# A fused conditional residual kernel: unrolled tile loop, row-half hidden product, LoRA B factors loaded in halves

**Profile.** How to read it: one execution, slowest core, us unless ns; L and a number is a source line. 1 busy time by engine, 2 the same in 40 slices (tenths; PEclk the granted TensorE clock), 3 DMA queues, 4 the chain that set the end, 5 groups by cost and what they waited for, 6 DMA issues and landing times.

```text
span 1058.9 us, 23118 instructions
## 1 busy us (share of the span) xinstructions
PE 994.0 (94%) x8532; PEld 753.9 (71%) x8532; DVE 569.3 (54%) x1260; ACT 311.9 (29%) x541; POOL 304.6 (29%) x547
## 2 busy tenths in 40 slices
PE   1579989999999899999999999989999999999998
PEld 1447856868686776858687786858687686868694
DVE  5678864636364454626464464636455363646443
ACT  3455642322222322312232232312232232222211
POOL 2221225150514215150422415150331515051020
PEclk9999999999999999999999999999999999999999
DMA  9750413030302103030200203030020303030000
GB/s 207 257 180 1 161 36 105 4 105 2 108 2 69 41 4 105 4 106 1 89 20 16 94 4 105 2 108 1 27 81 4 107 4 105 1 108 2 12 21 20
DMA packets 28145, 64.27 MB, mean 61 GB/s; under 512 B 5893, under 2 KB 9166, under 8 KB 28046
## 3 DMA queue, kind: packets, MB, share of 16 engines
q1 hardware_dynamic: 20350, 34.47, 10.3%
q0 software_dynamic: 7168, 28.32, 8.0%
q10 hardware_dynamic: 528, 0.00, 0.0%
HBM read 50.98 MB, written 11.80 MB: 59 GB/s over the span
## 4 chain that ended last, share of the span: by engine, by line
PE 88%; issue 5%; DVE 3%; ACT 1%; POOL 1%; DMA 1%; POOLq 0%; SPq 0%; ACTq 0%; DVEq 0%
PE gu_ps L1332 42%; PE d_ps L1353 22%; PE gu_ps L1343 7%; PE h_ps L1264 5%; PE o_ps L1276 3%; PE o_ps L1387 2%; PE h_ps L1305 1%; PE d_ps L1358 1%; PE o_ps L1388 1%; PE d_ps L1249 1%; PE h_ps L1306 1%; PE h_ps L1315 1%; DMA x<-in_x 1%; PE x_ps L1289 1%; PE h_ps L1289 1%
## 5 line engine op out<-in xcount | busy, mean ns | idle before, releaser
L1332 PE MATMUL gu_ps<-xT,w_gu 128*128 128x256 f16 x4224 | 521.3, 273 | 0.3 <-issue 0.2
L1332 PEld LDWEIGHTS gu_ps<-xT,w_gu 128*128 128x128 f16 x4224 | 400.1, 98 | 65.2 <-issue 19.7
L1353 PE MATMUL d_ps<-dn,act_t 128*128 128x512 f16 x1056 | 238.4, 379 | 2.2 <-ACT act_t L755 2.2
L747 ACT ACTIVATE th<-gu_ps,u_gu 128x256 f32<-128x256 f32 x176 | 81.5, 471 | 381.6 <-PE gu_ps L1343 381.5
L1353 PEld LDWEIGHTS d_ps<-dn,act_t 128*128 128x128 f16 x1056 | 101.4, 98 | 116.7 <-issue 2.4
L1059 DVE SCALAR_TENSOR_TENSOR silu<-th,gu_ps 128x256 f32<-128x256 f32 x176 | 73.8, 419 | 201.8 <-ACT th L747 201.8
L1343 PE MATMUL gu_ps<-tT,b_gu 128*128 128x128 f16 x1408 | 136.9, 219 | 12.6 <-issue 11.2
L1343 PEld LDWEIGHTS gu_ps<-tT,b_gu 128*128 128x128 f16 x1408 | 108.4, 98 | 21.7 <-issue 12.0
L1062 DVE SCALAR_TENSOR_TENSOR act<-gu_ps,u_gu,silu 128x256 f32<-128x256 f32 x176 | 85.2, 484 | 6.2
L571 POOL PARTITION_ALL_REDUCE a_max<-a_max x16 | 5.6, 351 | 263.6 <-DVE a_max L1068 263.6
L1100 DVE SCALAR_TENSOR_TENSOR o_tile<-d_ps,a_exp,x 128x512 f32<-128x512 f32 x32 | 24.0, 751 | 102.3 <-PE d_ps L1358 102.3
(11 more groups left out here) (193 smaller groups left out, 962.6 us busy)
## 6 DMA issues: line engine op xcount, KB each, us to landing
x<-in_x SPq DMA_DIRECT2D x32, 256.0 KB, 4.2
out<-o_tile SPq DMA_DIRECT2D x32, 256.0 KB, 2.0
b_up_tab<-bg_out SPq DMA_DIRECT2D x8, 352.0 KB, 3.2
wgu_st<-in_L_cond_W_down SPq DMA_DIRECT2D x2, 1376.0 KB, 7.7
wgu_st<-in_L_cond_W_gate SPq DMA_DIRECT2D x1, 2560.0 KB, 14.2
wgu_st<-in_L_cond_W_up SPq DMA_DIRECT2D x1, 2560.0 KB, 13.8
dn<-in_L_cond_A_down SPq DMA_DIRECT2D x1, 1376.0 KB, 6.6
w_gu<-in_L_cond_B_gate SPq DMA_DIRECT2D x1, 1280.0 KB
```

The source lines that it names most:

```text
L747: nc.scalar.activation(th[:, (t.par + c) % 2, :], gu_ps[(t.par + c) % 2][:, 0, :], ACT.Tanh, scale=u_gu[t.par][:, 0:1].bitcast(F32)).then_ ...
L1332: nc.tensor.matmul(bank[:, g, :], w_gu[:, h, i, cols_f], xT[t.par][:, j, h, :], start=h + k == 0, stop=False)
L1353: nc.tensor.matmul(d_ps[s][:, :], act_t[:, i, c, s * P:(s + 1) * P], w_dn[:, c, j, :], start=first and k == 0, stop=False)
```

**Starting point.**

| | before |
|---|---|
| median of 3 runs | 1060.87 us (1060.04 to 1062.96) |
| the profiled execution | 1060.64 us |
| its span | 1058.9 us |
| TensorE busy | 994.0 us, 94% of the span |
| VectorE busy | 569.3 us, 54% |
| ScalarE busy | 311.9 us, 29% |
| GpSimd busy | 304.6 us, 29% |
| chain that ended last | PE 88%, issue 5%, DVE 3% |

**Reference program.**

```python
# first layer, by batch: channels c masked, W and b of the batch's session
h = einsum('bct,bch->bht', x * cmask, W_sess[sess]) + b_sess[sess]
h = gelu(h)                                        # 64 hidden
x = x + (einsum('bht,hs->bst', h, W2) + b2) * tmask
# second layer, row by row of 512; lora_add adds 0.5 * B[a] (A[a] x) of the batch's adapter a
gate = lora_add(x @ W_gate.T, x, A_gate, B_gate)
up   = lora_add(x @ W_up.T,   x, A_up,   B_up)
act  = silu(gate) * up
x = x + lora_add(act @ W_down.T, act, A_down, B_down)
```

**Modification.**

- The loop over pairs of tiles is written out, so that all tile numbers are constants.
- `hidden` uses for each half of its output only the 64 rows of the weights and of x that are not zero in it. The two halves, which go to two PSUM banks, alternate.
- At the start the A factors are loaded ahead of the B factors, and each B factor in two halves of 8 adapters, each with its own semaphore, reduction and permutation.
- The first tile's block-diagonal weights are made by ScalarE and VectorE (`weight_blocks`, `w_in_lo`) and no longer by GpSimd. Its first layer goes ahead of the transposes of the B factors.
- The matmuls on constants (`keep_warm`) move: three go, five come behind the first `lora_t`, on another bank.

The diff, without the longer arrays and the call sites that only change their arguments:

```diff
@@ -252,7 +252,7 @@
 
         s_small = sem("small_loaded")
         s_ids = sem("ids_loaded")
-        s_ld = {k: sem(f"{k}_loaded") for k in ("ag", "bg0", "bg1", "wg", "wu", "ad", "bd", "wd0", "wd1")}
+        s_ld = {k: sem(f"{k}_loaded") for k in ("ag", "bg00", "bg01", "bg10", "bg11", "wg", "wu", "ad", "bd", "wd0", "wd1")}
         s_iota = sem("iotas_ready")
         s_zero = {k: sem(f"{k}_padding_zeroed") for k in ("w", "bg", "ad", "wd")}
         s_perm = {k: sem(f"{k}_permuted") for k in ("bg0", "bg1", "bd")}
...
@@ -381,13 +381,11 @@
 
         ACT_CHUNKS = [slice(c, min(c + 2, FC)) for c in range(0, FC, 2)]
 
-        def over_tiles(eng, step):
+        def over_tiles(step):
 
 
             last = TILES // 2 - 1
-            step(Tile(0, 0), True, True)
-            step(Tile(0, 1), True, True)
-            with eng.Fori(1, last) as pair:
+            for pair in range(last):
                 for par in range(2):
                     step(Tile(pair, par), True, True)
             step(Tile(last, 0), True, False)
...
@@ -414,12 +412,14 @@
             for b in range(2):
                 sp.dma_start(b_sess2[:, b * HID:(b + 1) * HID], b_sess).then_inc(s_ids, 16)
 
+            for k, a in enumerate((A_gate, A_up)):
+                sp.dma_start(ag_st[k], a.rearrange("l (h a) r f -> (l a r) h f", h=HALF_AR)).then_inc(s_ld["ag"], 16)
             for g, b in enumerate((B_gate, B_up)):
                 blocks = b.rearrange("l a (p f) r -> p (l a) (f r)", p=NFB).rearrange("p a (f r) -> p a f r", r=RANK)
-                for rows in (slice(0, NFB_EVEN), slice(NFB_EVEN, NFB)):
-                    sp.dma_start(bg_st[g][rows], blocks[rows]).then_inc(s_ld[f"bg{g}"], 16)
-            for k, a in enumerate((A_gate, A_up)):
-                sp.dma_start(ag_st[k], a.rearrange("l (h a) r f -> (l a r) h f", h=HALF_AR)).then_inc(s_ld["ag"], 16)
+                for h in range(2):
+                    half = slice(h * ADAPTERS // 2, (h + 1) * ADAPTERS // 2)
+                    for rows in (slice(0, NFB_EVEN), slice(NFB_EVEN, NFB)):
+                        sp.dma_start(bg_st[g][rows, half], blocks[rows, half]).then_inc(s_ld[f"bg{g}{h}"], 16)
             for s in range(SPT):
                 load_x(Tile(0, 0), s)
             for k in range(2):
...
@@ -575,9 +575,8 @@
             READIED_FIRST = 4
             first = Tile(0, 0)
             pool.wait_ge(s_tab, 1)
-            for t in (first, first.next()):
-                stage_cols(t)
-                gather_w_sess(t)
+            stage_cols(first)
+            gather_w_sess(first)
 
             def all_squares(at, end):
 
...
@@ -586,7 +585,8 @@
 
             pool.wait_ge(s_sq_dve, 1)
             all_squares(SQ_A, SQ_W)
-            block_diagonal(first)
+            stage_cols(first.next())
+            gather_w_sess(first.next())
 
             pool.wait_ge(s_phi, G_A)
             pool.wait_ge(s_plo, G_A)
...
@@ -698,6 +698,16 @@
                 src = wd_st[:, 2 * k:2 * k + 2, 0:F]
                 square_sum(SQ_DW + k, src, junk_as(junk[1], src))
 
+            def weight_blocks(t, s):
+
+                sc.wait_ge(ws_loaded[t.par], 16 * SPT)
+                sc.wait_ge(cols_ready, t.n + 1)
+                for dst in (w_blk[s], first_block_parts(t, s)[1][:, 0, :, :]):
+                    for b in range(BPS):
+                        mask = cols[t.par][:, s, C_WMASK + b:C_WMASK + b + 1]
+                        blk = nc.scalar.activation(dst[:, b, :], w_sess_g[t.par][s][:, :], ACT.Copy, scale=mask)
+                    blk.then_inc(wblk_ready, 1)
+
             def split_x(t, s):
 
                 q = SPT * t.n + s
...
@@ -770,18 +780,24 @@
             first = Tile(0, 0)
 
             for g in range(2):
-                sc.wait_ge(s_ld[f"bg{g}"], 32)
-                nc.scalar.activation(bg_perm[g].rearrange("p f (a r) -> p a f r", r=RANK), bg_st[g], ACT.Copy
-                                     ).then_inc(s_perm[f"bg{g}"], 1)
+                for h in range(2):
+                    half = slice(h * ADAPTERS // 2, (h + 1) * ADAPTERS // 2)
+                    sc.wait_ge(s_ld[f"bg{g}{h}"], 32)
+                    nc.scalar.activation(bg_perm[g].rearrange("p f (a r) -> p a f r", r=RANK)[:, half], bg_st[g][:, half], ACT.Copy
+                                         ).then_inc(s_perm[f"bg{g}"], 1)
             split_x(first, 0)
-            hi_parts(0, G_A + 8)
+            for s in range(SPT):
+                weight_blocks(first, s)
+            hi_parts(0, G_A)
             hidden(first, 0)
             split_x(first, 1)
-            hi_parts(G_A + 8, G_A + 12)
+            hi_parts(G_A, G_A + 4)
             sc.wait_ge(s_small, 16 * (2 + BPS))
             first_out(first, 0)
             hidden(first, 1)
-            hi_parts(G_A + 12, G_AB)
+            hi_parts(G_A + 4, G_A + 8)
+            first_out(first, 1)
+            hi_parts(G_A + 8, G_AB)
 
 
             def squares_w_gate(k):
...
@@ -790,16 +806,15 @@
 
             sc.wait_ge(s_ld["wg"], 32)
             squares_w_gate(0)
-            first_out(first, 1)
             squares_w_gate(1)
+            for s in range(SPT):
+                x_hi(first, s)
 
             sc.wait_ge(s_ld["wu"], 32)
             quarter = FC * H // 4
             for k in range(2):
                 src = in_wgu[:, FC * H + (2 + k) * quarter:FC * H + (3 + k) * quarter]
                 square_sum(SQ_W + 4 + k, src, junk_as(junk[0], src))
-            for s in range(SPT):
-                x_hi(first, s)
             hi_parts(G_AB, G_AHEAD)
             t_hi(first)
 
...
@@ -976,6 +991,13 @@
                 wait(dve, h_ready, 2 * q)
                 parts = first_block_parts(t, s)[0]
                 nc.vector.tensor_tensor(parts[:, 1, :], x1[t.par][:, s, :], parts[:, 0, :], ALU.subtract).then_inc(xin_lo_ready, 1)
+
+            def w_in_lo(t, s):
+
+                dve.wait_ge(wblk_ready, 2 * (SPT * t.n + s + 1))
+                parts = first_block_parts(t, s)[1]
+                nc.vector.tensor_tensor(parts[:, 1, :, :], w_blk[s][:, :, :], parts[:, 0, :, :], ALU.subtract
+                                        ).then_inc(win_ready, 1)
 
             def first_out(t, s):
 
...
@@ -1103,11 +1125,13 @@
             first = Tile(0, 0)
 
             settle()
-            for g in range(2):
-                dve.wait_ge(s_ld[f"bg{g}"], 32)
-                largest(SQ_B + g, in_w_gu[0:NFB, 2 * HALF_AR * H + g * AR * FB:2 * HALF_AR * H + (g + 1) * AR * FB])
             dve.wait_ge(s_ld["ag"], 16 * n_loads["ag"])
             largest(SQ_A, in_w_gu[:, 0:2 * HALF_AR * H].rearrange("p (g n) -> p g n", g=2))
+            for g in range(2):
+                for h in range(2):
+                    dve.wait_ge(s_ld[f"bg{g}{h}"], 32)
+                    at = 2 * HALF_AR * H + (2 * g + h) * AR * FB // 2
+                    largest(SQ_B + 2 * g + h, in_w_gu[0:NFB, at:at + AR * FB // 2])
             squared(SQ_A, SQ_W)
 
             dve.wait_ge(s_small, 16 * (2 + BPS))
...
@@ -1115,27 +1139,29 @@
                 nc.vector.tensor_copy(w2_pair[b * HID:(b + 1) * HID, b * ROWS:(b + 1) * ROWS],
                                       w2_st[b * HID:(b + 1) * HID, :]).then_inc(s_w2, 1)
             x_in_lo(first, 0)
+            for s in range(SPT):
+                w_in_lo(first, s)
             dve.wait_ge(s_sq_all, 1)
-            scales_ab(GU_SET, SQ_A, s_scale["gu_ab"])
-            lo_parts(0, G_A + 8)
-
+            scales_ab(GU_SET, SQ_A, 4, s_scale["gu_ab"])
+            lo_parts(0, G_A)
+            x_in_lo(first, 1)
+            lo_parts(G_A, G_A + 4)
+            first_out(first, 0)
+            lo_parts(G_A + 4, G_A + 8)
             dve.wait_ge(s_ld["wg"], 32)
             dve.wait_ge(s_zero["w"], 2)
             largest(SQ_W + 2, in_wgu[:, 8 * H:FC * H])
-            x_in_lo(first, 1)
-            lo_parts(G_A + 8, G_A + 12)
-            first_out(first, 0)
-            lo_parts(G_A + 12, G_AB)
             first_out(first, 1)
             x_max_own(first)
+            lo_parts(G_A + 8, G_AB)
             dve.wait_ge(s_ld["wu"], 32)
             largest(SQ_W + 3, in_wgu[:, FC * H:FC * H + FC * H // 2])
             squared(SQ_W + 2, SQ_W + 4)
             x_scale(first)
+            for s in range(SPT):
+                x_lo(first, s)
             dve.wait_ge(s_sq_all, 2)
             scales_w(GU_SET, SQ_W, 6, s_scale["gu_w"])
-            for s in range(SPT):
-                x_lo(first, s)
             x_unscale(first)
 
             dve.wait_ge(s_pps, G_AB)
...
@@ -1217,16 +1243,16 @@
             nc.tensor.matmul(o_ps[:, H - BPS * RANK:H], sel[:, 0, :], sel[:, 1, 0:BPS * RANK], start=True, stop=True
                              ).then_inc(s_sp, 1)
 
-            def keep_warm(n):
+            def keep_warm(n, bank):
 
                 for _ in range(n):
-                    nc.tensor.matmul(h_ps[0][:, :], ident[:, :], t_iota[:, :], start=True, stop=True)
```

(58 more changed lines are left out.)

**Estimate beforehand.** TensorE was taken to bound the kernel from the second tile on. Jumps 17.8, row halves 12 and start 3 summed to 33 us, so 1060.9 - 33 = 1028 us, range 1013 to 1041.

**Effect.** The edit saved 2.9% of the run time.

| | before | after |
|---|---|---|
| median | 1060.45 us (1059.48 to 1062.96) | 1029.69 us (1025.08 to 1032.25) |
| ratio after to before | | 0.9705, 95% interval 0.9664 to 0.9746 |
| the profiled execution | 1060.64 us | 1025.08 us |
| its span | 1058.9 us | 1023.0 us |
| TensorE busy | 994.0 us | 973.5 us |

The kernel became 30.8 us faster. The profiled execution is the fastest of the four after, so its trace accounts for 35.9 us of span, 5 us more than the medians do.

The account below looks back on a forecast made before the run.

Parts of the forecast that it names:

- The jumps: Five stream tiles with a loop jump take 311.64 us against 293.87 us without; unrolling should give back 17.8 us.
- The strongest way that the forecast saw to a slower kernel: Straight code fetched late stalls 3.6 us in each of 14 tiles, halves don't overlap; near 1090 us; slower given 0.03.
- The row halves: Hidden product: neighbours in different rows and banks run side by side; 0.4 us from each of 30 products, 12 us.
- The step that failed: Hidden product: six weight loads take 1.24 us, half-row loads cost as much as whole; step likeliest 1.1 us, from 1.51.
- The start: Start stage: the new order fills ScalarE's 6.99 us wait, but weight blocks move onto ScalarE; given 3 us.

Follow-up runs that it names:

- the two halves in turn: The changed kernel with half rows kept, but the three hidden products of one half ahead of the three of the other; 1029.80 us (1029.21 to 1030.42).

**Why the prediction was right in its total, wrong in one term and unproven in another.**

The change gained 30.8 us, from 1060.45 to 1029.69 us. The cause is two prices of TensorE's time that it no longer pays: the waits at the loop's jumps and the half-empty hidden product. With both removed and the old start kept, the kernel took 1027.04 us, which is all of the gain as far as the runs can tell (its ratio to before is 0.9726, 0.9661 to 0.9791). With the loop put back the changed kernel took 1050.65 us, 21.0 us more; with whole rows put back 1045.12 us, 15.4 us more. (By the ratios to the kernel before on the same chip, 0.9919 and 0.9873 against 0.9705, it is 22.7 and 17.8 us.) Together this is more than the gain, in part because the jumps put back cost 22.1 us by the windows of their tiles, against 17.8 us in the kernel before. The forecast was 1028 us.

- The jumps, forecast at 17.8 us from the five tiles that held one: right. The trace before had 311.64 us in these five tiles and 293.87 us in five others, and after the change no tile holds such a gap. A loop of four tiles a round with a single jump paid for one jump only (59.98 us in that tile, 57.70 us in one without), so the price belongs to the jump and not to tile numbers in registers. It is no fixed price: 2.1 to 5.4 us for a jump in the kernel before. TensorE ran 31 matmuls after each of the five jumps (27 with the loop put back) and then stood for 1.5 to 3.3 us, with no other engine to wait for. Each of these waits ended 1.3 to 1.6 us after a read by the queue that loads instructions. The strongest way that the forecast saw to a slower kernel, straight code that comes too late for TensorE, did not show: the changed kernel's profile has 68 such reads and no such wait. In the Trainium skill, "Runtime: NRT & Kernel Launch", section "Instruction fetch mechanics", a taken branch whose target lies outside the stretch that was fetched ahead has to wait until the target is fetched. The traces agree with a wait for code, though most of it comes 27 or 31 matmuls behind the jump.
- The row halves, forecast at 0.4 us for a product and 12 us: the mechanism was right, the size wrong. The step of a hidden product, from its start to the next matmul, fell from 1.51 to 0.89 us, 0.62 us, and a tile by 1.05 us, 14.7 us in 14 tiles. The step that failed was that six weight loads bound the product at about 1.1 us, since a load of half the rows costs as much as a whole one. Each does, 185 against 188 ns (medians); but loads into different rows overlap, and six end within 0.53 us. With both halves on the same 64 rows the loads took 1.22 us, the step 1.59 us, and the kernel 1050.72 us. The Trainium skill, "TensorE: Matmul & The Clock Gate", section "The mechanism" of its Part 3, says that weight loads overlap with running matmuls where the row groups differ; the traces agree: four loads run beside the first two matmuls in the first 0.30 us of a product with halves in different rows, two in the first 0.27 us on the same rows.
- The start, forecast at 3 us: not shown. The changed kernel's profile has the first down product 4.3 us earlier than before, 1.5 us of it without the new start (147.09 us before, 145.61 us with the old start, 142.83 us). But the kernel with the old start took 1027.04 us (1025.32 to 1036.05) and the one with the new start 1029.69 us (1025.08 to 1032.25), and profiles of other kernels with the new start are only 0.6 to 1.5 us ahead of the old one.
- Not foreseen: new waits for x. In the changed kernel's profile the stream lost 2.0 us to them. They do not come with the shorter tile alone: with the old start and tiles of 57.70 us the hidden product waited 0.3 us for x, with the new start and whole rows, tiles of 58.77 us, 3.0 us. In six profiles with the new start these waits were 2.0 to 6.7 us; why is not shown. In the profile with the two halves in turn, otherwise no slower, the tile after the first down product took 62.31 us and not 57.88 us, with a wait of 2.68 us for x and, at the start of it, a granted clock of 0.79 over 8 us. These 4.4 us are a good part of the 7.2 us between the changed kernel's fastest and slowest run; but only one of its runs has a trace, so the cause of the spread stays open.

That the total came so near was in part luck: a term too small by 3 us stood beside a term of 3 us that brought nothing to be seen in the time.

**What to carry to other kernels.**

Where tiles of one stream differ in time, compare the tiles with a loop jump to those without: the difference is what unrolling is worth, here 17.8 us. A product with half of its rows zero is worth splitting into row halves on TensorE when the two go to different rows and banks (one bank for both was not run); the loads of the weights overlap too, and the order of the two halves in the program did not matter here. After such a change, look for a load that had just been early enough.

**What the runs showed of the hardware.**

Matmuls of different rows did not keep the order of the kernel's text. With the three products of rows 0 to 63 ahead of the three of rows 64 to 127, a matmul of each ran side by side in three pairs, and the step was 0.91 us against 0.89 us with the two alternating. The third and the sixth matmul of the text, which carry the signals, started together as the last pair, at 521.75 and 521.77 us. The Trainium skill, "TensorE: Matmul & The Clock Gate", section "The mechanism" of its Part 3, says that matmuls start strictly in program order. The measurement differs, and it decides; that the compiled program still had the order of the text is taken here and not shown.

By what ends it, the wait behind a jump is one for code. The trace has a queue for instructions, and a window of 6 us around one such wait in the kernel before holds one read of it:

```profile
q8 instruction: 1, 0.02, 1.0%
```

This read of 0.02 MB began at 345.87 us and ended at 346.81 us, and TensorE went on at 348.17 us, 1.4 us later. The other four waits of the kernel before, the five with the loop put back and the two of the single jump, at it and 27 matmuls behind it, ended 1.3 to 1.6 us after such a read ended, though the twelve waits themselves took 0.7 to 3.3 us. What sets the moment of the read is not shown.

A jump costs more than its wait. The windows of the kernel before around one jump (us; PE busy, PEld, DVE, ACT, POOL; then the granted clock), and the hidden product behind it:

```profile
704.00:708.00 4.00, 3.91 (x36) 3.01 (x33) 1.72 (x3) 0.63 (x1) 2.25 (x6) 1.00 0.90 351
708.00:711.50 3.50, 0.23 (x1) 0.10 (x1) 0.00 (x0) 0.00 (x0) 2.70 (x4) 1.00 0.48 169
711.50:715.50 4.00, 3.84 (x14) 2.63 (x15) 0.91 (x2) 2.33 (x4) 2.88 (x8) 0.57 0.13 40
715.50:719.50 4.00, 4.00 (x34) 2.81 (x32) 2.00 (x4) 0.99 (x3) 0.41 (x1) 1.00 0.00 0
...
711.66 2.63 PE L1264 MATMUL h_ps<-x_in,w_in 128*128 128x512 f32 x6 [0.21 <-issue]
```

TensorE was idle for 3.27 of 3.5 us, and in the next 4 us the granted clock was 0.57 in the mean, mostly its lower level of 1.2 GHz. The hidden product there took 2.63 us, where it takes 1.67 us at the upper level. Not every wait has this behind it: of the five tiles with a jump the one with this wait and one with a wait of 1.52 us had a granted clock of 0.97, and the one with a wait of 2.89 us had 1.00. Of the 17.8 us that the five jumps cost in the kernel before, 12.5 us were idle (311.64 us less 299.18 us busy) and 5.3 us longer busy time (299.18 us against 293.87 us); with the loop put back into the changed kernel it was 15.0 and 7.1 us.
